# A projection in tiles of 128, 128 and 32 rows with the values made on token partitions, and the fold moved to late slots of a head

### What does this kernel compute?

```python
def emha(x, wr, br, wqkv, we, be):          # B=4, D=288, E=144, HEADS=8, DH=18, SF=4
    xr = einsum('bdn,ed->ben', x, wr) + br[None, :, None]
    q, k, v = split(xr.transpose(0, 2, 1) @ wqkv.T, 3, axis=-1)
    q, k, v = (rs(a) for a in (q, k, v))    # (b, HEADS, SF, 1024, DH)
    attn = softmax(einsum('bhsnd,bhsmd->bhsnm', q, k) * SCALE)
    o = einsum('bhsnm,bhsmd->bhsnd', attn, v)
    return einsum('ben,fe->bfn', tokens(o), we) + be[None, :, None]

t = _gn(x)
for wr, br, wqkv, we, be in three_blocks:
    cols = unfold(t)
    t = fold(emha(layernorm_cols(cols, ln_g, ln_b), wr, br, wqkv, we, be) + cols)
y = x + (_gn(x) + elu(conv3x3(t, conv_w, conv_b)))
```

### Which lines change?

- Queries and keys (288 rows) become two tiles of 128 rows and one of 32. The 32-row tile is made with four groups of 128 tokens, one on each quarter of the partitions, so it has 128 columns (`qkv_rest`). It needs the rstd in that layout, which a second spread and a second copy give (`spread_rstd4`, `take_rstd4`).
- Values are made with the image as the stationary operand and the weights (144 columns) as the moving one, so tokens come out on partitions (`v_tokens`). The transposes and `value_rows` are gone; ScalarE applies the token's rstd as it copies the values out. The value's bias is put, at the start of the program, into the constant row of the fold's weights.
- The fold stands in slots 25, 27, 29 and 31 of a head, its result is added at slot 31, and it is stored when the next head begins.

The core of the diff; semaphore counts, the set-up of the biases and the part ahead of the loop follow the same edits:

```diff
+WIDE = (BANK, BANK, P)
...
             def store_part(g, t):
-                lo = VA if t == 2 else 0
-                row = MT * t
                 sp.wait_ge(l_done, START + 3 * g + t + 1)
                 sp.nop(nofuse=True)
-                sp.dma_start(
-                    qkp[(g // CHUNKS) % 2, :, row:row + MT - lo, bass.ds((g % CHUNKS) * BANK, BANK)]
-                    .rearrange("a r n -> r a n"),
-                    parts[lo:MT, t, :, :]).then_inc(part_stored[t], 16)
+                rows = qkp[(g // CHUNKS) % 2, :, P * t:min(P * t + P, QK), bass.ds((g % CHUNKS) * BANK, BANK)]
+                if t < 2:
+                    sp.dma_start(rows.rearrange("a r n -> r a n"), parts[:, t, :, :]).then_inc(part_stored[t], 16)
+                else:
+                    for j in range(4):
+                        sp.dma_start(rows[:, :, j * P:(j + 1) * P].rearrange("a r n -> r a n"),
+                                     parts[32 * j:32 * j + 32, t, :, 0:P]).then_inc(part_stored[t], 16)
...
+                    sp.wait_ge(post_in, START + 160 * (p + 1))
+                    sp.nop(nofuse=True)
+                    store_new(p)
                     load_fold(p + 1)
                     load_we(p + 1)
...
+            def spread_rstd4(g):
+
+                pe.wait_ge(rstd4_done, START + g)
+                for j in range(4):
+                    last = mm(aux[0][32 * j:32 * j + 32, P:2 * P], guess[:, 1, j:j + 1].to_broadcast([P, 32]),
+                              ident[:, :], start=True, stop=True)
+                last.then_inc(rb4_ready, 1)
...
-                    if t >= 2:
-                        pe.wait_ge(qn_ready, START + 4 * g + t - 1)
-                last = mm(aux[t % 2][0:MT, :], wc[:, i * 3 * E + t * MT:i * 3 * E + (t + 1) * MT],
+                last = mm(aux[t][:, :], wc[:, i * 3 * E + t * P:i * 3 * E + (t + 1) * P],
...
-            def turn_v(g, a2):
-
-                pe.wait_ge(act_split, START + 5 * g + 5)
-                pe.wait_ge(qn_ready, START + 4 * g + 3 + a2)
-                for a in range(2 * a2, 2 * a2 + 2):
-                    o = (a % 2) * E
-                    pe.transpose(aux[a2][:, o + VA:o + E], vrow[:, 1, a * P:(a + 1) * P], ident[0:MT, 0:MT])
-                    last = pe.transpose(aux[a2][:, o:o + VA], vrow[0:VA, 0, a * P:(a + 1) * P],
-                                        ident[0:VA, 0:VA])
-                last.then_inc(vt_ready, 1)
+            def qkv_rest(g, par):
+
+                pe.wait_ge(qn_ready, START + 3 * g + 1)
+                for i in range(3):
+                    for j in range(4):
+                        last = mm(aux[0][32 * j:32 * j + 32, 0:P], wc[:, i * 3 * E + 2 * P:i * 3 * E + QK],
+                                  T3c[:, par, i + 2 * j:i + 2 * j + 2, :].rearrange("p y x -> p (y x)"),
+                                  start=(i == 0), stop=(i == 2))
+                last.then_inc(qkv_ready, 1)
+
+            def v_tokens(g, par, j):
+
+                if j % 2 == 0:
+                    pe.wait_ge(qn_ready, START + 3 * g + (3 if j == 0 else 2))
+                o = (j % 2) * E
+                for i in range(3):
+                    last = mm(aux[j // 2][:, o:o + E],
+                              T3c[:, par, i + 2 * j:i + 2 * j + 2, :].rearrange("p y x -> p (y x)"),
+                              wc[:, i * 3 * E + QK:(i + 1) * 3 * E], start=(i == 0), stop=(i == 2))
+                if j % 2:
+                    last.then_inc(vt_ready, 1)
 
 
             def fold(p, part, turned, loads):
                 if part == 0:
-                    pe.wait_ge(we_in, START + 16 * loads)
+                    pe.wait_ge(we_in, START + 48 * loads)
                     pe.wait_ge(norm_done, START + p + 1)
                     pe.wait_ge(vt_used, START + turned)
...
-                folded = p + 1 if post else 0
-                fold_slots = (1, 3, 5, 7)
-                qkv_slots = (9, 10, 11, 14, 15, 16, 17, 18, 20, 21, 22, 24)
+                folded = p + par if post else 0
+                fold_slots = (25, 27, 29, 31)
+                qkv_slots = (9, 10, 11, 14, 15, 16)
+                v_slots = (21, 22, 24, 25)
...
-                                fold(p, fold_slots.index(q), 2 * g - 1 if pre else 2 * UN, p + 1)
+                                if q == fold_slots[0] and last == 0:
+                                    pe.wait_ge(dve_front, START + 2)
+                                fold(p, fold_slots.index(q), 2 * g + 1 if pre else 2 * UN, p + 1)
...
                                 k = qkv_slots.index(q)
-                                if k == 9:
+                                qkv(g, par, k // 3, k % 3, folded, g - LEAD + 2)
+                            if q == 18:
+                                qkv_rest(g, par)
+                                spread_rstd4(g)
+                            if q in v_slots:
+                                j = v_slots.index(q)
+                                if j == 2:
                                     pe.wait_ge(ct_ready, START + 2 * n + 3)
-                                qkv(g, par, k // 3, k % 3, folded, g - LEAD + 2)
-                            if q in (27, 28):
-                                turn_v(g, q - 27)
+                                v_tokens(g, par, j)
...
+            def take_rstd4(g):
+                act.wait_ge(rb4_ready, START + g + 1)
+                act.activation(rstd4[:, :], aux[0][:, P:2 * P], ACT.Copy).then_inc(rstd4_done, 1)
+
             def high_part(g, t):
 
-                act.wait_ge(qn_ready, START + 4 * g + t + 1)
-                act.wait_ge(part_stored[t], START + 16 * g)
-                act.activation(parts[:, t, 0, :], qn[:, t, :], ACT.Identity, bias=cq[:, t:t + 1]).then_inc(act_split, 1)
-
-            def value_rows(g, t):
-                act.wait_ge(qn_ready, START + 4 * g + t + 1)
-                act.wait_ge(vt_ready, START + 2 * g)
-                rows = VA if t == 2 else MT
-                act.activation(vrow[0:rows, t - 2, :], qn[0:rows, t, :], ACT.Identity,
-                               bias=cq[0:rows, t:t + 1]).then_inc(act_split, 1)
+                act.wait_ge(qn_ready, START + 3 * g + t + 1)
+                act.wait_ge(part_stored[t], START + part_incs[t] * g)
+                n = WIDE[t]
+                act.activation(parts[:, t, 0, 0:n], qn[:, t, 0:n], ACT.Identity, bias=cq[:, t:t + 1]).then_inc(act_split, 1)
 
             def take_v(g, a2):
+
                 act.wait_ge(vt_ready, START + 2 * g + a2 + 1)
-                act.activation(Vall[:, bass.ds((g % VRING) * 4 + 2 * a2, 2), :].rearrange("p k e -> p (k e)"),
-                               aux[a2][:, 0:2 * E], ACT.Copy).then_inc(vt_used, 1)
+                for j in range(2 * a2, 2 * a2 + 2):
+                    last = act.activation(Vall[:, bass.ds((g % VRING) * 4 + j, 1), :].rearrange("p k e -> p (k e)"),
+                                          aux[a2][:, (j % 2) * E:(j % 2 + 1) * E], ACT.Copy, scale=guess[:, 1, j:j + 1])
+                last.then_inc(vt_used, 1)
...
-                            if q in (14, 18, 22):
-                                high_part(g, (q - 14) // 4)
-                            if q in (24, 26):
-                                value_rows(g, 2 + (q - 24) // 2)
-                            if q in (28, 29):
-                                take_v(g, q - 28)
+                            if q in (14, 18, 20):
+                                high_part(g, (14, 18, 20).index(q))
+                            if q == 19:
+                                take_rstd4(g)
+                            if q in (23, 26):
+                                take_v(g, (q - 23) // 3)
...
             def scale(g, t):
-                dve.wait_ge(qkv_ready, START + 4 * g + t + 1)
-                dve.wait_ge(rstd_done, START + g + 1)
-                dve.wait_ge(act_split, START + 5 * (g - 1) + reads[t])
-                dve.tensor_tensor(qn[:, t, :], aux[t % 2][0:MT, :], rstd[0:MT, :], ALU.mult).then_inc(qn_ready, 1)
+                n = WIDE[t]
+                dve.wait_ge(qkv_ready, START + 3 * g + t + 1)
+                dve.wait_ge(rstd4_done if t == 2 else rstd_done, START + g + 1)
+                dve.wait_ge(act_split, START + 3 * (g - 1) + t + 1)
+                dve.tensor_tensor(qn[:, t, 0:n], aux[t % 2][:, 0:n], (rstd4 if t == 2 else rstd)[:, :],
+                                  ALU.mult).then_inc(qn_ready, 1)
...
-                            if pre and half and q in (13, 17, 21, 25):
-                                scale(g, (q - 13) // 4)
-                            if pre and half and q in (15, 19, 23):
-                                residue(g, (q - 15) // 4)
-                            if post and par == 0 and half and q == 8:
+                            if pre and half and q in (13, 17, 20):
+                                scale(g, (13, 17, 20).index(q))
+                            if pre and half and q in (15, 19, 22):
```

(109 more changed lines are left out.)

83 lines of the change are left out of this document (49 added, 34 removed).

### What does the profiler show before the change?

How to read it: one execution, slowest core, us unless ns; L and a number is a source line. 1 busy time by engine, 2 the same in 40 slices (tenths; PEclk the granted TensorE clock), 3 DMA queues, 4 the chain that set the end, 5 groups by cost and what they waited for, 6 DMA issues and landing times.

```text
span 7728.3 us, 186127 instructions
## 1 busy us (share of the span) xinstructions
PE 7431.8 (96%) x52148; PEld 3114.7 (40%) x52148; DVE 4991.8 (65%) x9805; ACT 3979.4 (51%) x7375; POOL 1528.7 (20%) x1510
## 2 busy tenths in 40 slices
PE   3899989999999999999999999999999999899999
PEld 1434434444444444444444444444444433343333
DVE  3577757777777777777777777777777677322222
ACT  0256646666666666665666666666666566400000
POOL 0212112222222222222222222222222200110000
PEclk9889989999999999999999999999999999999999
DMA  3212222232222223222222222222322222321100
GB/s 71 61 56 63 61 54 80 71 81 68 80 70 75 76 64 79 70 80 69 80 70 80 70 77 72 71 78 65 80 69 80 68 67 64 67 46 18 32 18 4
DMA packets 494544, 503.17 MB, mean 65 GB/s; under 512 B 249504, under 2 KB 376080, under 8 KB 493412
## 3 DMA queue, kind: packets, MB, share of 16 engines
q1 hardware_dynamic: 493780, 492.97, 23.9%
HBM read 352.15 MB, written 138.27 MB: 63 GB/s over the span
## 4 chain that ended last, share of the span: by engine, by line
PE 93%; DVE 2%; ACT 1%; issue 1%; DMA 1%; SPq 1%; ACTq 0%; POOL 0%; DVEq 0%; POOLq 0%
PE wsum L826 20%; PE two L807 19%; PE score L815 19%; PE aux L749 13%; PE score L973 9%; PE aux L776 5%; PE aux L724 2%; PE two L959 1%; PE two L982 1%; PE aux L734 1%; PE aux L761 1%; PE aux L760 1%; ACT Pt L1051 1%; PE wsum L966 1%; DVE mxs L1265 1%
## 5 line engine op out<-in xcount | busy, mean ns | idle before, releaser
L1265 DVE TENSOR_REDUCE mxs<-two 128x1 f32<-128x512 f32 x6144 | 4051.8, 685 | 1694.4 <-PE two L807 1676.5
L1051 ACT ACTIVATE Pt<-score 128x512 f32<-128x512 f32 x6144 | 3483.5, 598 | 2359.9 <-PE score L815 2331.0
L815 PE MATMUL score<-Q,K 111*128 111x512 bf16 x6144 | 2352.4, 383 | 54.0 <-ACT Pt L1051 29.5
L807 PE MATMUL two<-K,Q 108*128 108x512 bf16 x6144 | 2360.1, 385 | 32.4 <-DVE mxs L1265 16.8
L826 PE MATMUL wsum<-Pt,Vh 128*32 128x256 f32 x24576 | 1650.5, 386 | 1.9 <-ACT Pt L1051 1.8
L749 PE MATMUL aux<-T3c,wc 96*108 96x512 f32 x2304 | 1199.1, 608 | 20.4 <-DVE qn L1253 14.8
L807 PEld LDWEIGHTS two<-K,Q 108*128 108x128 bf16 x6144 | 618.5, 101 | 1279.3 <-DVE mxs L1265 597.0
L815 PEld LDWEIGHTS score<-Q,K 111*128 111x128 bf16 x6144 | 598.4, 98 | 1173.7 <-ACT Pt L1051 960.7
L826 PEld LDWEIGHTS wsum<-Pt,Vh 128*32 128x32 f32 x24576 | 642.7, 109 | 805.8 <-issue 434.5
L1448 POOL COPY Vh<-Vall 128x144 f32 (+1 forms) x384 | 117.9, 307 | 3220.9 <-PE wsum L826 3219.4
L973 PE MATMUL score<-Vall,w2s 96*128 (+1 forms) x1536 | 676.8, 597 | 0.0
(11 more groups left out here) (133 smaller groups left out, 3565.6 us busy)
## 6 DMA issues: line engine op xcount, KB each, us to landing
qkp<-parts SPq DMA_DIRECT2D x192, 324.0 KB
wc<-wc_all SPq DMA_DIRECT2D x87, 486.0 KB
Q<-qkp SPq DMA_DIRECT2D x384, 108.0 KB
K<-qkp SPq DMA_DIRECT2D x384, 108.0 KB
OPc<-o_pad SPq DMA_DIRECT2D x48, 742.5 KB
Rb<-rden_pad SPq DMA_DIRECT2D x192, 185.6 KB
o_pad<-On SPq DMA_DIRECT2D x1536, 20.6 KB
Q<-qkp SPq DMA_DIRECT2D x384, 72.0 KB
```

Source lines behind the costliest of these rows:

```text
L807: mm(p1_bank(k, par, alone), Q6[0:PROD, par, tile], K6[0:PROD, par, s * SPAN + i * BANK:s * SPAN + (i + 1) * BANK], start=True, stop=True) ...
L815: mm(score[i][:, :], K6[:, par, tile], Q6[:, par, s * SPAN + i * BANK:s * SPAN + (i + 1) * BANK], start=True, stop=True).then_inc(p2_ready, 1)
L1051: act.activation(Pt[:, kt % 4, i * BANK:(i + 1) * BANK], score[i][:, :], ACT.Exp, scale=SCALE).then_inc(exp_done, 1)
L1265: dve.tensor_reduce(mxs[:, s // 2, i, (s % 2) * 8 + q:(s % 2) * 8 + q + 1], p1_bank(2 * (8 * s + q) + i, par, alone), AX_X, ALU.max).then_ ...
```

### How long did it take before?

| | before |
|---|---|
| time, median of 3 (lowest to highest) | 7722.28 us (7721.04 to 7729.3) |
| the profiled execution's own time | 7730.2 us |
| its span | 7728.3 us |
| TensorE (PE) busy | 7431.8 us, 96% |
| its weight loads (PEld) busy | 3114.7 us, 40% |
| VectorE (DVE) busy | 4991.8 us, 65% |
| ScalarE (ACT) busy | 3979.4 us, 51% |
| GpSimd (POOL) busy | 1528.7 us, 20% |
| granted TensorE clock, mean | 0.986 |

### What did the forecast say?

TensorE, 99% busy in almost every slice of the attention loop, was taken as the bound. Net savings of 1.2 to 3.4 us a chunk, 115 to 330 us over 96 chunks, plus 28.7 us of waits, gave 7,540 us (7,420 to 7,670).

### Faster or slower?

Run time went up by 0.51%.

The changed kernel takes 7763.5 us (median of five, 7745.6 to 7773.9), the kernel before 7721.0 us beside it: ratio 1.0051, 95% interval 1.0039 to 1.0062. The change makes the kernel 0.5% slower; 7,540 us was forecast.

A forecast was written before the change was run, and what follows sets the result against it.

The forecast's parts named there:

- wide matmuls: Projection matmuls of 512 columns, 12 a chunk, each stretching its slot by an estimated 0.78 us; six stay: -4.7 us a chunk.
- the narrow and the value matmuls: Added per chunk: twelve 32-row matmuls, about 0.9 us, and twelve of 144 columns, 24 records of 149 ns, 3.6, perhaps 3.0 us.
- careful sum: Projection's net change on TensorE from matmuls and transposes removed and matmuls added: -1.2 us a chunk, over 96 chunks.
- 3.4 us by busy time: Projection's net saving a chunk if the matmuls of 512 columns count at their 1.04 us busy time.
- the second spread: Four added matmuls in each chunk of the projection, claimed to cost 0.3 us.
- the wait for GpSimd that the forecast had struck out: The fold's 28.7 us of waiting for GpSimd, claimed to go because its inputs get nearly a head more time.
- what is taken from a slot moves the end almost fully: Attention loop: TensorE is 99% busy in almost every slice, so work added to or taken from a slot moves the end.
- The strongest way to lose: Value matmuls at 290 ns a record cost 7 us a chunk and longer projection chain stalls slots: about 7,790 us; slower 0.08.

### Why was the prediction wrong?

**The main cause.** The change is slower because it brought TensorE three waits in every pair of heads (one turn of the main loop; the fold stands in the first, the even one), and they cost more than the projection saves: 5.7 us a pair against 4.4 us. They are SyncE's in-order DMA queue, which holds back a store (2.0 us a pair), a GpSimd multiply that holds VectorE (1.2 us), and a loop branch that waits for its code, with half-clock matmuls behind it (2.6 us). Taken away one after the other from the changed kernel at 7763.5 us, they gave: with the fold and its store back in their old places 7717.5 us, with the multiply moved as well, to slots where no VectorE instruction of the main loop was held, 7638.5 us, and with the loop's code shifted by 128 instructions besides 7560.1 us. That is some 200 us, and it turns 0.5% slower into 2.0% faster (0.9802, 0.9785 to 0.9818). Taken on its own in the changed kernel, the branch's wait gave 39 us, cutting the multiply to one row of 18 gave 8 us, which is within the spread of the runs, and putting the held store first in the queue cost 127 us.

**The projection: right, and of the forecast size.** The prediction took six of twelve wide matmuls off, added the narrow and the value matmuls, and came to 1.2 us a chunk in its careful sum and 3.4 us by busy time. The 3.4 doesn't follow from its terms: six wide matmuls at 1.04 us instead of 0.78 add 1.6 us, which makes 2.8. A head ahead of the main loop, which has no fold, went from 62.18 to 59.99 us, 2.2 us; the busy time of projection and transposes fell from 1406 to 1096 us, 3.2 us in each of 96 chunks. The value matmuls took 160 ns a record (369.7 us for 2304), where 149 were reckoned, the second spread 0.4 us a chunk for 0.3. With the three waits out, a pair of heads takes 127.94 us against 132.35 us, the same 2.2 us a head, and the kernel 7560 us. That this is 20 us from the forecast is partly luck: the fold stands in its old slots there, so the wait for GpSimd that the forecast had struck out is back (23.9 us), and the last nine heads lose 26 us.

**The step that failed: the sum had TensorE's work alone, and new waits stood in it at nothing.** The prediction reasoned that TensorE is busy almost all the time, so what is taken from a slot moves the end almost fully. It was busy (4858.6 of 4897 us in the main loop before), and the step holds where nothing else comes to stand in the slots: the heads ahead of the main loop gained 2.2 us each. But it was carried over to the whole kernel without asking what else the change moves. The runs showed in its place the 5.7 us of waits a pair, 217 us over 38 pairs, more than the 182 us that were forecast as saved.

**The move of the fold was counted as a gain only.** The prediction gave its input nearly a head more time, worth some 28.7 us of one wait for GpSimd, and that wait did go. It did not ask what the move does to the queue that feeds everything. The fold's result is now ready only at the end of the even head, so its store goes out in the odd head, in front of the next fold's loads, and all that stands behind them is late: the store of the scores' corrections was issued 17 us after its data instead of 11.6 us, and TensorE waited 58.2 us for it in 38 pairs. With that store put first, slot 15 fell from 4.55 to 2.84 us, but the kernel took 7890.7 us: the store of the attention's sums, further back in the same queue, was late then, and TensorE waited 109.8 us for the ScalarE copy that needs it.

**GpSimd's multiply: not in the prediction at all.** It takes 5.2 us in both kernels. Before, it ran in slots 13.9 to 16.1 and held VectorE where VectorE had time to spare: of 36 pairs, 11 had an instruction over 2 us. Two slots later it met the chain on the row maxima, and held an instruction of 0.17 us for 3.4 us in every pair. With the multiply cut to one row, no instruction was held. The Trainium skill says as much ("SBUF — State Buffer", section "Who interferes with whom"): a VectorE instruction with two SBUF inputs contends with a GpSimd instruction that reads SBUF, and one with at most one, outside the modes that use both ports, does not. The trace agrees: a 16-column operation and a subtraction, each of two SBUF tiles, were held for 3.4 to 3.5 us, and maxima from PSUM under the same multiply took their 0.68 us. Two inputs are not needed, though: a 16-column cast of one SBUF tile, 0.17 us elsewhere, was held for 4.8 to 5.0 us in the last heads of the kernel with all three waits out.

**The loop's branch: neither seen nor foreseeable from the rows.** It took 2.60 us instead of 0.37 us, because the end of TensorE's loop, grown from 2,385 to 2,526 records, came to lie where a fetch of code began only with the branch. A shift of 128 instructions ahead of the loop, at the same length, brought it to 0.36 us, and 78 us back (7638.5 to 7560.1 us). The Trainium skill ("Runtime: NRT & Kernel Launch", section "Instruction fetch mechanics") says that code comes in blocks of 16 KiB, and that a taken branch whose target isn't at hand waits for a fetch. The runs agree where the branch waits, with 16,384 bytes a fetch and 2.2 us lost. That the branch of the same loop, 2,525 records long, takes 0.36 us when a fetch has begun 4.5 us or more ahead of it is from the runs alone.

**The clock made the waits dearer.** In 35 pairs of the main loop the kernel before has no half-clock stretch and the changed one 25, 99 us in all, most of about 3 us and one of 17: 15 behind the gap of TensorE at the loop's end, ten around those in slots 15 to 17. With all three waits gone there is none.

**The strongest way to lose was the wrong one.** The prediction feared the value matmuls at 290 ns a record and a projection chain that stalls slots, 7,790 us. The time came close to that number by another road, which is luck: they cost 160 ns, and TensorE's wait for the projection's scaling was the 14.8 us that it had been.

**What stays open.** In the last nine heads the kernel with all three waits out is some 26 us slower than the kernel before (544.4 against 518.2 us): there the moved multiply has no work of GpSimd's ahead of it, begins in slot 18 and holds that cast of VectorE in four heads, and TensorE waits 14.1 us for the maxima behind it; the rest wasn't followed. Nor was it why the gap at the branch was followed by 15 half-clock stretches in the changed kernel and, at 2.37 us a branch, by 3 in the kernel with the fold back and the multiply moved.

### What carries over to other kernels?

When a step of a tuned loop moves to another slot, list what it feeds and follow each of those through its in-order queue: what now stands ahead of which store or load, and which engine will start something else at another time. The price of a move is read from the slots where its followers land, not from the step itself; and putting one late store first only makes another late, if the queue is as long as before. If a loop loses a couple of microseconds at its end with "issue" as the reason, look at the branch and the code fetches before looking for a data wait: here a shift of the code by 128 instructions was all that it needed.

### What did the runs show of the hardware that was not expected?

- A loop branch on TensorE took 0.36 to 0.37 us where a fetch of code had begun 3.5 us or more ahead of it, and 2.4 to 2.6 us where it began with the branch, for loops of 2,365 to 2,526 records; the place decided, not the length.
- Gaps of 0.8 to 1.9 us on average (52.4 us in 62, 58.2 in 38, 70.5 in 37), in a TensorE that was busy otherwise, brought 25 stretches at 1.2 GHz in 35 pairs (matmuls of 0.38 us took 0.59); with only the branch's gap left there were 3.
- A GpSimd multiply of 5.2 us cost 0.1 us a pair in slots 13.9 to 16.1 of the kernel before (a pair against two heads without a fold and the fold's own 7.9 us), and 2.2 us in slots 15.0 to 17.3 of the changed kernel with its fold put back, where slots 17 to 19 have less of TensorE's work.
- It held VectorE instructions of 0.16 to 0.17 us, with two SBUF inputs and with one, for 3 to 5 us, and no maximum from PSUM.
